# Adding a table onto another by a transfer in the node stage of a graph network

**Trace summary.** The page is one execution under the profiler, slowest core; times in us unless marked ns, Lnnn a source line. Parts: engine busy times, 40 slices in busy tenths (PEclk is TensorE's granted clock), DMA queues, the critical chain, the costliest instruction groups (busy, mean ns, idle before and its releaser), DMA issues. The chain is left out here.

```text
span 2466.9 us, 62157 instructions
## 1 busy us (share of the span) xinstructions
PE 1718.5 (70%) x18847; PEld 1272.1 (52%) x18847; DVE 1977.2 (80%) x6080; ACT 1253.6 (51%) x3021; POOL 1759.4 (71%) x1492
## 2 busy tenths in 40 slices
PE   0334457765666566665888887888888888658886
PEld 0223346654555455553555565555555555446664
DVE  2998988884555499997998888888988898748887
ACT  0769667773444366664444444444444444336654
POOL 6877777766777677764888888888888888843331
PEclk9999986776666666667979889889888889779998
DMA  2035224446989633335555555555555555457875
GB/s 54 10 89 146 53 70 141 138 137 156 211 203 210 150 115 107 115 105 116 100 98 94 93 94 95 96 96 95 95 95 93 93 94 93 55 138 190 201 187 120
DMA packets 553045, 286.13 MB, mean 116 GB/s; under 512 B 354304, under 2 KB 470888, under 8 KB 552912
## 3 DMA queue, kind: packets, MB, share of 16 engines
q1 hardware_dynamic: 351484, 236.05, 34.5%
q0 software_dynamic: 87808, 22.57, 12.8%
q10 hardware_dynamic: 113620, 26.05, 5.5%
HBM read 180.98 MB, written 103.48 MB: 115 GB/s over the span
## 5 line engine op out<-in xcount | busy, mean ns | idle before, releaser
L1738 POOL DMA_INDIRECT backward<-h_sums,h_put_src x392 | 637.6, 1627 | 137.4 <-issue 82.0
L435 POOL DMA_INDIRECT ring<-in_x_dram,src_get x308 | 325.0, 1055 | 93.9 <-issue 91.4
L895 PE MATMUL bank<-spread,lanes 128*128 128x256 f32 x392 | 208.9, 631 | 191.8 <-ACT lanes L1074 100.3
L1074 ACT ACTIVATE lanes<-off,one 128x256 f32<-128x256 f32 (+1 forms) x294 | 159.8, 544 | 219.2 <-PE bank L898 166.4
L1728 POOL DMA_INDIRECT h_y_src<-y_rows,get_c x196 | 208.5, 1064 | 82.1 <-issue 82.1
L753 DVE TENSOR_TENSOR node_sums<-node_sums,bank 128x128 f32 (+1 forms) x588 | 213.4, 363 | 66.8 <-PE bank L898 14.9
L453 POOL DMA_INDIRECT ring<-means,get_c x196 | 201.3, 1027 | 81.5 <-issue 59.5
L453 POOL DMA_INDIRECT late<-means,get_c x196 | 200.7, 1024 | 70.6 <-issue 48.2
L902 PE MATMUL bank<-spread,lanes 128*128 128x128 f32 x784 | 162.3, 373 | 68.5 <-DVE spread L735 45.9
L895 PEld LDWEIGHTS bank<-spread,lanes 128*128 128x128 f32 x392 | 88.4, 280 | 221.8 <-ACT lanes L1074 122.2
L2000 PE MATMUL bank<-h_unpack,h_s_part 128*32 128x512 bf16 x588 | 200.4, 494 | 0.0
(11 more groups left out here) (312 smaller groups left out, 5979.4 us busy)
## 6 DMA issues: line engine op xcount, KB each, us to landing
means<-node_sums SPq DMA_DIRECT2D x98, 256.0 KB
backward<-zeros SPq DMA_DIRECT2D x98, 256.0 KB, 3.0
h_y_win<-y_lanes SPq DMA_DIRECT2D x392, 64.0 KB
h_rows<-src_padded SPq DMA_DIRECT2D x98, 256.0 KB
x_in<-means SPq DMA_DIRECT2D x49, 256.0 KB, 3.3
y_rows<-y_out SPq DMA_DIRECT2D x49, 256.0 KB
y_lanes<-y_out SPq DMA_DIRECT2D x49, 256.0 KB
h_at<-place_dram SPq DMA_DIRECT2D x98, 128.0 KB
```

Of the source, the lines that this page charges most:

```text
L435: pool.indirect_dma_start(ring[n % RING][:, u, :], None, x, bass.IndirectOffsetOnAxis((get[SRC][:, n, u:u + 1] if n >= FIRST else first_id ...
L895: nc.tensor.matmul(bank[h][:, 0:w], lanes[h][:, 0, :], spread[h][:, 0:w], start=True, stop=False)
L1074: nc.scalar.activation(lanes[h][:, 0:t, :], off[:, 0:t, :], ACT.Relu, bias=one[:, 0:1], scale=-1.0).then_inc(lanes_ready, 1)
L1738: pool.indirect_dma_start(backward[u // 2], bass.IndirectOffsetOnAxis(ix_put[m % 2][:, u:u + 1].bitcast(U32), 0), sums[m % 2][:, u, 0:D], ...
```

**Starting point.**

| what | value |
|---|---|
| median of 3 runs | 2458.87 us (2456.64 to 2467.71) |
| profiled execution | 2468.57 us, span 2466.9 us |
| granted TensorE clock, mean | 0.818 |
| busy over the span | PE 1718.5, DVE 1977.2, ACT 1253.6, POOL 1759.4 us |
| node stage | loads of `backward` start at 2174.8 us, the last at 2423.8 us |
| 2250 to 2300 us, busy | PE 42.74, DVE 43.01, ACT 31.15, POOL 17.55 us |
| the same stretch | granted clock 1.00, transfer share 0.78, 195 GB/s |

**Task.**

```python
def _L1_gnn_ref(x, edge_index, edge_attr, W1f, b1f, W2f, b2f, W1b, b1b, W2b, b2b, W1n, b1n, W2n, b2n):
    ...
    flow_fwd = _mlp(fwd_in, W1f, b1f, W2f, b2f)
    fwd_agg = jax.ops.segment_sum(flow_fwd, future, num_segments=x.shape[0])
    bwd_in = jnp.concatenate([x_past, x_future, edge_attr], axis=1)
    flow_bwd = _mlp(bwd_in, W1b, b1b, W2b, b2b)
    bwd_agg = jax.ops.segment_sum(flow_bwd, past, num_segments=x.shape[0])
    flow_total = jnp.concatenate([fwd_agg, bwd_agg], axis=1)
    return _mlp(flow_total, W1n, b1n, W2n, b2n)
edge_index = jnp.stack([src, dst])
x = _layernorm(x + _L0_gnn_ref(x, edge_index, 3), axis=-1)
x = _layernorm(x + _L1_gnn_ref(x, edge_index, edge_attr_16, ...), axis=-1)
return x
```

**Change tried.** The first table is loaded by SyncE into `back`. GpSimd waits for it and issues a transfer that adds the second table onto `back` (`accum_op=ALU.add`). In its next body GpSimd waits for that and copies `back` into the right half of `fb`. The load of a group waits on `back_copied`, and TensorE waits for both copies. `even` and `odd` are gone.

```diff
-                yb, fb, odd = pair("yb", [P, Q, D]), pair("fb", [P, Q, 2 * D]), pair("odd", [P, Q, D])
-                even = pair("even", [P, Q, D])
+                yb, fb = pair("yb", [P, Q, D]), pair("fb", [P, Q, 2 * D])
+                back = pair("back", [P, Q, D])
...
                         def body(c, h, j, parts):
 
                             if fast:
-                                hold(sp, sums_in, 2 * (c - 1))
-                                sp.dma_start(even[h][:, :, :].rearrange("p q d -> p (q d)"), by_run(backward[0], c)).then_inc(flows_in[h], 16)
-                                sp.dma_start(odd[h][:, :, :].rearrange("p q d -> p (q d)"), by_run(backward[1], c)).then_inc(flows_in[h], 16)
+                                hold(sp, back_copied, c - 1)
+                                sp.dma_start(back[h][:, :, :].rearrange("p q d -> p (q d)"), by_run(backward[0], c)
+                                             ).then_inc(flows_in[h], 16)
...
+                        def copy_back(c, h, j):
+                            pool_hold(pool, odd_in[h], 16 * (j + 1))
+                            nc.gpsimd.tensor_copy(fb[h][:, :, D:], back[h][:, :, :]).then_inc(back_copied, 1)
+
                         def body(c, h, j, parts):
                             if fast:
+                                pool_hold(pool, flows_in[h], 16 * (j + 1))
+                                pool.dma_start(back[h][:, :, :].rearrange("p q d -> p (q d)"), by_run(backward[1], c),
+                                               accum_op=ALU.add).then_inc(odd_in[h], 16)
                                 pool_hold(pool, turned, 2 * (c - 1))
                                 nc.gpsimd.tensor_copy(fb[h][:, :, 0:D], node_sums[:, bass.ds(c * GB, GB), 0:D]
                                                       ).then_inc(sums_in, 1)
-                                pool_hold(pool, flows_in[h], 32 * (j + 1))
-                                nc.gpsimd.tensor_tensor(out=fb[h][:, :, D:], in0=even[h][:, :, :], in1=odd[h][:, :, :],
-                                                        op=ALU.add).then_inc(sums_in, 1)
+                                if not (isinstance(c, int) and c == 0):
+                                    copy_back(c - 1, 1 - h, j + h - 1)
...
                         over_chunks(pool, body)
+                        if fast:
+                            copy_back(NN, 0, NN // 2)
...
                             if fast:
-                                hold(pe, sums_in, 2 * (c + 1))
+                                hold(pe, sums_in, c + 1)
+                                hold(pe, back_copied, c + 1)
```

More of the change, by code:

```diff
@@ L2136, in nodes_out @@
                                                "sq_ready", "var_ready", "rs_ready", "res_ready", "chain", "sums_in"))
-                inverted = nsem("inverted")
+                inverted, back_copied = nsem("inverted"), nsem("back_copied")
+                odd_in = [nsem(f"odd_in{i}") for i in range(2)]
                 y_view, flow_view, out_view = node_views(y_table, D), node_views(flows, 2 * D), node_views(out, D)
```

**Forecast.** GpSimd's round, with the load's landing inside it, was to bound the node stage: 0.18 + 3.2 + 1.03 + 0.69 + 0.69 + 0.3 = 6.1 us against 5.24 us. With 44 to 64 us more over 49 groups: 2512 us, range 2480 to 2560.

**After the run.** The kernel now needs 1.5% more time.

The kernel after the change takes 2499.01 us (median of 4 runs, 2495.24 to 2501.67) against 2459.47 us before (4 runs, 2456.64 to 2467.71). The ratio is 1.0151, with a 95% interval of 1.0126 to 1.0176: slower by 1.5%.

The account below looks back on a forecast made before the run.

Parts of the forecast that it names:

- GpSimd doesn't set the pace before the change: Node stage before: GpSimd is busy 17.6 of 50 us, VectorE 43.0, so GpSimd doesn't set the pace.
- The round of GpSimd, put at 6.1 us: Node stage after: load issue, landing, adding issue, two copies and handing over in series, 6.1 us against 5.24 us.
- 3.2 us of landing: GpSimd's round: the load released by the last copy back takes 3.2 us to land, all inside the round.
- a share of 0.3 us for handing over: GpSimd's round: handing over between engines and four waits, estimated at 0.3 us together.
- The adding issue: GpSimd's round: issuing the software transfer that adds the second table, 1.03 us, after a gather of 128 rows.
- The two copies: GpSimd's round: the copy of the sums and the copy back, 0.69 us each.
- A loss of 0.9 to 1.3 us for each of 49 groups: Node stage: each group's round grows by this against 5.24 us, 44 to 64 us in all.
- a load stretched by fuller transfer engines: Node stage: transfer queues, already busy for 0.78 of the time, may stretch the load a little.
- The adding transfer would be hidden: Node stage: the adding transfer has some 6 us before anybody needs it, so its landing should cost nothing.
- VectorE's last multiplication, held up beside GpSimd's addition, would lose its delay: VectorE's node-stage round: the multiplication falls from 0.89 us to 0.69 us.
- the way to a time that isn't slower: Load lands in 2.8 us, issue costs 0.5 us, multiplication 0.69 us: 2450 us; faster 0.06, within 0.5% 0.08.

**Why the prediction was right.**

**The main cause.** In the kernel before, the tables' loads are issued two groups ahead, and GpSimd finds them landed. In the change SyncE may issue a load only after GpSimd's last copy of a round, and GpSimd begins the next round by waiting for that load. So GpSimd's round is work plus landing time: 2.02 us + 0.18 us + 3.94 us = 6.14 us, against a pace of 5.24 us before. With four buffers instead of two for the first table, and the adding transfer kept, the kernel took 2454.61 us where the one before took 2464.65 us (ratio 0.9953, interval 0.9937 to 0.9969). With both tables loaded plainly and added by GpSimd, but with loads and waits in the order of the change, it took 2493.31 us against the same 2464.65 us, slower by 1.0%, and GpSimd waited for a load in every one of 26 rounds looked at. The other half of the cause is the work in that serial round. With the adding transfer left out (and with it the second table), the same order took 2442.61 us: 3.90 us of wait and 1.16 us of work make a round of 5.06 us, shorter than the 5.24 us of before. The transfer's issue adds 0.86 us to a round that has nothing to spare.

**GpSimd doesn't set the pace before the change.** Right. In the kernel before, GpSimd waited 158.5 us in the stage for TensorE to free a buffer.

**The round of GpSimd, put at 6.1 us.** The mechanism was right and the sum too, but its terms were off in both directions. The waiting was put at 3.2 us of landing with a share of 0.3 us for handing over; from the load's issue to GpSimd's next instruction it was 3.94 us, while the landing itself stayed at a median of 3.2 us. The adding issue was put at 1.03 us, the price of an indirect gather, and cost 0.86 us. The two copies were put at 1.38 us and cost 1.16 us, since back to back on GpSimd they start 0.55 us apart. The waiting was 0.44 us too low, issue and copies together 0.39 us too high; that these cancel is luck.

**A loss of 0.9 to 1.3 us for each of 49 groups, and 2512 us in all.** Somewhat too high. The sum itself was 6.1 - 5.24 = 0.86 us, and the rest allowed for a load stretched by fuller transfer engines. It wasn't stretched: it landed in a median of 3.2 us before and after. Over the stage the mean round went from 5.29 to 6.19 us, which makes 43.3 us over 48 rounds; the time rose by 39.5 us, to 2499.01 us.

**The adding transfer would be hidden.** Right: it landed in 4.1 us, and GpSimd waited for it 3.8 us in the whole stage.

**VectorE's last multiplication, held up beside GpSimd's addition, would lose its delay.** That was part of the way to a time that isn't slower, and it did happen: 1022 ns before and 692 ns after, on average between 2250 and 2400 us. What was missed is that the delay only moved: the pass that adds `yb` went from 692 to 1683 ns, since GpSimd's copies now run beside it. Both passes have two inputs in SBUF. Three delayed passes read from the timelines each end about 0.55 us after GpSimd's last copy or addition ends: 2302.95 after 2302.39 and 2309.07 after 2308.52 in the change, 2308.50 after 2307.95 before. The Trainium skill, SBUF — State Buffer, Who interferes with whom, says that a VectorE instruction with two SBUF inputs contends with a GpSimd instruction that reads SBUF, and that the loser blocks fully; the traces agree, as the delayed pass looks as if it had done nearly all its 0.69 us after GpSimd was through.

**That delay doesn't set the pace of the change.** It fills time in which VectorE would wait for TensorE. The chain that ended last runs through it, with 33.9% of the time between 2300 and 2320 us on that pass, because a delay inside an instruction is shown as work. With the pass reading PSUM instead (the bias left out), it fell to 0.69 us. About 0.55 us of delay turned up in the pass that subtracts the mean, and VectorE stood waiting for TensorE for 32.2 us in 22 rounds. The kernel became slower still, 2539.46 us against 2466.26 us (ratio 1.0291, interval 1.0238 to 1.0344), with GpSimd waiting 5.0 us on average for each load, where it was 4.1 us in the change.

**What to carry to other kernels.**

When a step is turned into a transfer that builds on another transfer, draw the loop of every buffer: if the load is released by the last act of a round and waited for by the first act of the next, its landing is part of the round, in spite of its two buffers. Two more buffers made a loss of 1.5% into a gain of 0.5% here. An engine without idle time needn't be the bound: look for instructions that are longer than others of their shape, and test by taking the delay away.

**What the runs showed that wasn't expected.**

- A load's landing inside GpSimd's round is harmless while the round is short enough: with 3.90 us of idle time and 1.16 us of work in GpSimd's round the kernel was faster than before (0.9894, 0.9872 to 0.9917, the second table left out), with 4.12 and 2.02 us slower by 1.5%.
- An adding transfer of 256 KB takes twice the time of the transfer engines: 6.45 MB at 30.2% of them, against 6.31 MB at 14.5% for plain loads, in the same 150 us. With four buffers, where the engines were fuller, it was 1.4 times: 7.73 MB at 28.9% against 7.82 MB at 21.2%. The Trainium skill, DMA: Bandwidth & Descriptors, SWDGE vs HWDGE vs iDMA, says that adding in a transfer can only be issued from GpSimd; no run here tried another issuer, and what the issue takes of GpSimd's time is seen, 0.86 us each.
- With four buffers the transfer engines were busy all the time (share 1.02), landing took 4.9 to 5.8 us instead of 3.2 to 4.1 us, and the kernel was still faster than before: almost nothing waited for a landing, and VectorE's multiplication took 693 ns instead of 1022 ns.
- To free one pass of VectorE of a delay of 1.0 us made the kernel slower by a further 1.4% (1.0291 against 1.0151), as GpSimd's loads then landed later, in a median of 4.3 us instead of 3.2 us. Where the residual's load was issued within 2 us before or 0.75 us after such a load, GpSimd waited 5.1 us, otherwise 4.1 us, on average. That the bunched issue does this was read from the traces alone and isn't shown.
